# Latent attention: value products, projections and rotation dealt over a quad's ten places, split of the maxima on GpSimd

## What was changed

On TensorE the four value blocks stand at places 2, 4, 6, 8 in the order 0, 1, 3, 2 and wait for the part of the masks they need, counted by three increments a quad; block 2 is the last now. The other products are dealt over the places between: v's projection at places 0 and 3 of quad 0, transposes of xn at 5, of the split at 7; in quad 1 project at 3, the turn of y at 5, project_turned at 7; in quad 2 the output projection at 3 and 5, the transpose of the split at 7; in quad 3 project at 0, project_turned at 5. `otr` moves to place 1 of the quad after, its copy on ScalarE to place 9, normalising to place 3. GpSimd does the split of the maxima at the head of quads 0 and 2. VectorE's rotation is two steps with a semaphore each. The cosine attention, which shares the function, keeps its order.

```diff
+        PV_AT = {2: 0, 4: 1, 6: 3, 8: 2}
+            def split_maxima(b, g):                      # GpSimd
+                pool.wait_ge(S["s1_used"], UB * b + UB // 2 * (g + 1))
+                if past(2 * b + g, 1):
+                    pool.wait_ge(S["mT_ps"], 2 * b + g)
...
+                nc.gpsimd.tensor_copy(mparts[:, 0], m).then_inc(S["m_step"], 1)
+                pool.wait_ge(S["m_step"], 2 * b + g + 1)
+                nc.gpsimd.tensor_tensor(mparts[:, 1], m, mparts[:, 0], ALU.subtract).then_inc(S["m_ready"], 1)
-                    keep(pr[:, 0:4, 0:P])
+                    keep(pr[:, 0:4, 0:P]).then_inc(S["masked"], 1)
-                    keep(pr[:, 4:8, 3 * P:T])
+                    keep(pr[:, 4:8, 3 * P:T]).then_inc(S["masked"], 1)
+                    if live(i) and q == 0:
+                        split_maxima(i, 1)
+                    if live(i, -1) and q == 2:
+                        split_maxima(i + 1, 0)
+            def pv_causal(b, u, q, blk):                 # TensorE
+                pe.wait_ge(S["masked"], 3 * (4 * b + q) + (1, 2, 3, 2)[blk])
+                if blk == 0:
+                    pe.wait_ge(S["v_sb"], b + 1)
+                    if past(4 * b + q, 1):
+                        pe.wait_ge(S["o_sb"], 4 * b + q)
+                pv_blocks(b, u, q, (blk,))
-                    if n == 1 and live(i, -1):
+                    if n == 3 and live(i, -1):
                         project_v(i + 1, 1 - u, 1)
-                    if n == 4 and live(i):
+                    if n == 5 and live(i, -3):
+                        xn_t(i + 3)
+                    if n == 7 and live(i):
                         m_t(i, 1)
...
-                if live(i, 0 if q else 1):
-                    if 3 <= n < 7:
-                        pv(b, ub, qb, (n - 3,))
-                    if n == 9:
-                        otr(b, qb)
+                if n in PV_AT and live(i, 0 if q else 1):
+                    pv_causal(b, ub, qb, PV_AT[n])
+                b, qb = (i, q - 2) if q >= 2 else (i - 1, q + 2)
+                if n == 1 and live(i, 0 if q >= 2 else 1):
+                    otr(b, qb)
...
-                if n == 7 and live(i, 0 if q else 1):
+                if n == 9 and live(i, 0 if q else 1):     # ScalarE
                     o_copy(b, qb)
...
+                if latent and n == 0 and q % 2 == 0 and past(b, 1):   # VectorE, in maxima
+                    dve.wait_ge(S["m_ready"], 2 * b - 1 + q // 2)
-                    if q == 0 and live(i):
-                        split(i, 1)
-                    if q == 2 and live(i, -1):
-                        split(i + 1, 0)
...
+                if n == 3 and live(i, 0 if q >= 2 else 1):
+                    normalise(b, qb)
+                if q == 2 and n == 7 and live(i, 1):
+                    add_out(i)
-                if n == 6:
+                if n == 8:
                     if q == 0 and live(i):
                         m_copy(i, 1)
                     if q == 2 and live(i, -1):
                         m_copy(i + 1, 0)
-                    if q == 2 and n == 1:
-                        rope(i + 3, 0)
-                    if q == 3 and n == 5:
-                        rope(i + 3, 1)
+                    if q == 1 and n == 6:
+                        rope_straight(i + 3, 0)
+                    if q == 1 and n == 9:
+                        rope_turned(i + 3, 0)
+                    if q == 3 and n == 2:
+                        rope_straight(i + 3, 1)
+                    if q == 3 and n == 7:
+                        rope_turned(i + 3, 1)
```

More of the change, by code:

```diff
@@ L1041, in stacked_attention @@
             "part_ready", "store_done", "load0", "load1", "s1_ps", "s1_used", "s2_ps", "p_sb", "masked", "pv_ps", "o_sb", "otr_ps",
-            "rec_ready", "yt_ready", "yT_ps", "yT_sb", "out_ps", "out_done", "v_ps", "v_sb", "m_step", "m_ready",
+            "rec_ready", "yt_ready", "yT_ps", "yT_sb", "out_ps", "out_done", "v_ps", "v_sb", "m_step", "m_ready", "straight_ps",
             "mT_ps", "mT_sb", "mrow0", "mrow1", "qb_ready", "sum_ps", "floored", "ln_ready", "ls_ready", "sum_step")}
@@ L1180, in keep @@
                                                fill=0.0, base=0, channel_multiplier=-1)
+            def split_maxima(b, g):
+                pool.wait_ge(S["s1_used"], UB * b + UB // 2 * (g + 1))
+                if past(2 * b + g, 1):
+                    pool.wait_ge(S["mT_ps"], 2 * b + g)
+                m = mx[:, g].rearrange("p s h j -> p (s h j)")
+                nc.gpsimd.tensor_copy(mparts[:, 0], m).then_inc(S["m_step"], 1)
+                pool.wait_ge(S["m_step"], 2 * b + g + 1)
+                nc.gpsimd.tensor_tensor(mparts[:, 1], m, mparts[:, 0], ALU.subtract).then_inc(S["m_ready"], 1)
             def causal(b, q, part):
@@ L1283, in pv @@
                     return pv_blocks(b, u, q, blks)
-                if latent:
-                    pe.wait_ge(S["masked"], 4 * b + q + 1)
                 pe.wait_ge(S["p_sb"], UB * b + UQ * (q + 1))
@@ L1303, in pv_blocks @@
                         last = nc.tensor.matmul(ps_o[32 * j:32 * j + 32, blk * P:T], v[u][:, blk, 4 * q + j, :],
-                                                prob[q % 2][:, unit, col:col + width], start=blk == 0, stop=blk == TPB - 1)
-                if blks[-1] == TPB - 1:
+                                                prob[q % 2][:, unit, col:col + width], start=blk == 0, stop=blk == 2)
+                if blks[-1] == (2 if latent else TPB - 1):
                     last.then_inc(S["pv_ps"], 1)
@@ L1346, in project @@
                     pe.wait_ge(S["rope_t" if latent else "qb_ready"], 2 * b + 1)
-                last = nc.tensor.matmul(ps_b[:], weff[:, t], xnT[u][:], start=True, stop=True)
-                if not latent:
-                    last.then_inc(S["q_ps"], 1)
+                nc.tensor.matmul(ps_b[:], weff[:, t], xnT[u][:], start=True, stop=True)\
+                    .then_inc(S["straight_ps" if latent else "q_ps"], 1)
             def project_turned(b, u, t):
@@ L1387, in between @@
                         project_v(i + 1, 1 - u, 0)
-                    if n == 1 and live(i, -1):
+                    if n == 3 and live(i, -1):
                         project_v(i + 1, 1 - u, 1)
-                    if n == 4 and live(i):
+                    if n == 5 and live(i, -3):
+                        xn_t(i + 3)
+                    if n == 7 and live(i):
                         m_t(i, 1)
-                    if n == 7 and live(i, -3):
-                        xn_t(i + 3)
                 if q == 1:
-                    if n == 1 and live(i, -3):
+                    if n == 3 and live(i, -3):
                         project(i + 3, 1 - u, 0)
-                    if n == 2 and live(i, 1):
+                    if n == 5 and live(i, 1):
                         turn_y(i - 1)
@@ L1401, in between @@
                 if q == 2:
-                    if n == 4 and live(i, -1):
-                        m_t(i + 1, 0)
-                    if n == 7 and live(i, 1):
+                    if n == 3 and live(i, 1):
                         pe.wait_ge(S["yT_sb"], i)
@@ L1412, in between @@
                         project_out(0)
-                    if n == 8 and live(i, 1):
+                    if n == 5 and live(i, 1):
                         project_out(1)
+                    if n == 7 and live(i, -1):
+                        m_t(i + 1, 0)
                 if q == 3:
-                    if n == 1 and live(i, -3):
+                    if n == 0 and live(i, -3):
                         project(i + 3, 1 - u, 1)
-                    if n == 2 and live(i, -3):
+                    if n == 5 and live(i, -3):
                         project_turned(i + 3, 1 - u, 1)
                 b, qb, ub = (i, q - 1, u) if q else (i - 1, 3, 1 - u)
-                if live(i, 0 if q else 1):
-                    if 3 <= n < 7:
-                        pv(b, ub, qb, (n - 3,))
-                    if n == 9:
-                        otr(b, qb)
+                if n in PV_AT and live(i, 0 if q else 1):
[3 more added lines that the diff above has]
+                    otr(b, qb)
             def squares(b, t):
@@ L1542, in between @@
                 b, qb = (i, q - 1) if q else (i - 1, 3)
-                if n == 7 and live(i, 0 if q else 1):
+                if n == 9 and live(i, 0 if q else 1):
                     o_copy(b, qb)
-                if q == 0 and n == 8 and live(i, -1):
+                if q == 0 and n == 7 and live(i, -3):
+                    xnT_copy(i + 3, 1 - u)
+                if q == 1 and n == 0 and live(i, -1):
                     act.wait_ge(S["v_ps"], i + 2)
@@ L1550, in between @@
                         .then_inc(S["v_sb"], 1)
-                if q == 0 and n == 9 and live(i, -3):
-                    xnT_copy(i + 3, 1 - u)
-                if q == 1 and n == 4 and live(i, 1):
+                if q == 1 and n == 7 and live(i, 1):
                     turned_y(i)
```

(15 more changed lines are left out.)

## The computation

```python
x = x + 0.5 * L0_ffn(layernorm(x))
x = x + L0_attn(layernorm(x))          # the stage with tag la
...
def L0_attn(x):                        # 16 heads, head size 8
    q_lat, k_lat, v_lat = x @ Wq_down, x @ Wk_down, x @ Wv_down   # 64 wide a head
    q = concat([q_lat @ Wq_up_c, rope(q_lat @ Wq_up_e)])
    k = concat([k_lat @ Wk_up_c, rope(k_lat @ Wk_up_e)])
    v = v_lat @ Wv_up
    scores = q @ k.T / sqrt(8), causal
    return (softmax(scores) @ v) @ Wc
```

## The kernel as it stood

| | |
|---|---|
| median of 3 runs | 3446.1 us (3432.24 to 3456.34) |
| the profiled execution | 3443.58 us, span 3441.9 us |
| mean granted clock | 0.877 |
| busy over the span | PE 2859.7, DVE 2364.9, ACT 1852.8, POOL 1464.4 us |
| latent attention | about 830 to 1645 us of the span |
| steady part used below | 996 to 1491 us |

### One profiled run, no edit

One profiled execution on the slowest core, in us unless ns is written; L12 is line 12 of the kernel. 1 busy time (PEld: TensorE's weight loads), 2 busy tenths in 40 slices (PEclk: granted clock), 3 DMA queues, 4 the chain that ended last, 5 costly groups with the idle time before them and its releaser, 6 DMA issues. The chain is left out here.

```text
span 3441.9 us, 73030 instructions
## 1 busy us (share of the span) xinstructions
PE 2859.7 (83%) x24552; PEld 1877.4 (55%) x24552; DVE 2364.9 (69%) x6190; ACT 1852.8 (54%) x3771; POOL 1464.4 (43%) x1598
## 2 busy tenths in 40 slices
PE   7999998994799999999888999799595168887574
PEld 4777886773233333332476777678473135555452
DVE  5887776874788888883577777588672247776741
ACT  3776664551365656555377666456351057776430
POOL 1222336772344444432122232577355254542445
PEclk9999999996688888886899999999795579999775
DMA  2000000001322322220000000000233344553532
GB/s 77 0 0 1 0 0 1 0 0 53 78 67 75 75 69 65 74 75 2 25 1 0 1 0 0 1 0 0 69 103 62 73 113 129 131 128 95 128 89 31
DMA packets 157596, 162.91 MB, mean 47 GB/s; under 512 B 43216, under 2 KB 136016, under 8 KB 157008
## 3 DMA queue, kind: packets, MB, share of 16 engines
q1 hardware_dynamic: 148176, 152.43, 17.1%
q0 software_dynamic: 9216, 7.87, 1.7%
HBM read 84.57 MB, written 74.60 MB: 46 GB/s over the span
## 5 line engine op out<-in xcount | busy, mean ns | idle before, releaser
L1675 DVE CUSTOM_DVE_ANT_0 la_ps<-la_ps,la_tri 128x512 f32<-128x512 f32 (+3 forms) x1024 | 481.2, 514 | 143.2 <-PE la_ps L1266 135.6
L1534 ACT ACTIVATE la_prob<-la_ps 128x512 f32<-128x512 f32 x640 | 374.7, 602 | 323.8 <-PE la_ps L1277 317.2
L1179 POOL TENSOR_SCALAR_AFFINE_SELECT la_prob<-la_prob 128x512 f32<-128x512 f32 x256 | 159.4, 635 | 400.6 <-ACT la_prob L1534 400.5
L1266 PE MATMUL la_ps<-la_ks,la_qs 48*128 48x512 bf16 (+3 forms) x1024 | 272.5, 335 | 66.4 <-DVE la_mx L1675 51.8
L371 POOL TENSOR_TENSOR f2l_prob<-f2l_prob,f2l_rec 128x512 f32<-128x512 f32 x128 | 132.3, 1055 | 365.2 <-DVE f2l_rec L550 365.2
L371 POOL TENSOR_TENSOR f1l_prob<-f1l_prob,f1l_rec 128x512 f32<-128x512 f32 x128 | 133.8, 1066 | 333.8 <-DVE f1l_rec L550 333.8
L1277 PE MATMUL la_ps<-la_qs,la_ks 50*128 50x128 bf16 (+3 forms) x1024 | 261.3, 331 | 6.0 <-ACT la_prob L1534 4.5
L1303 PE MATMUL la_ps_o<-la_prob,la_v 128*32 128x512 f32 (+3 forms) x2048 | 238.2, 545 | 0.6 <-POOL la_prob L1179 0.6
L1277 PEld LDWEIGHTS la_ps<-la_qs,la_ks 50*128 50x128 bf16 x1024 | 69.7, 96 | 268.8 <-ACT la_prob L1534 147.3
L1673 DVE TENSOR_REDUCE ca_mx<-ca_ps 128x4 f32<-128x512 f32 x256 | 162.6, 680 | 48.1 <-PE ca_ps L1266 47.7
L1534 ACT ACTIVATE ca_prob<-ca_ps 128x512 f32<-128x512 f32 x256 | 140.2, 599 | 37.9 <-PE ca_ps L1277 35.9
(11 more groups left out here) (552 smaller groups left out, 8024.0 us busy)
## 6 DMA issues: line engine op xcount, KB each, us to landing
stack_image<-la_parts SPq DMA_DIRECT2D x192, 128.0 KB, 2.4
stack_image<-ca_parts SPq DMA_DIRECT2D x192, 128.0 KB, 2.3
la_qs<-stack_image SPq DMA_DIRECT2D x64, 192.0 KB, 3.4
la_ks<-stack_image SPq DMA_DIRECT2D x64, 192.0 KB, 4.3
ca_qs<-stack_image SPq DMA_DIRECT2D x64, 192.0 KB, 3.8
ca_ks<-stack_image SPq DMA_DIRECT2D x64, 192.0 KB, 4.9
gather_table<-m_xn SPq DMA_DIRECT2D x32, 256.0 KB, 2.3
gather_table<-m_pr SPq DMA_DIRECT2D x32, 128.0 KB, 2.2
```

The lines of the kernel that those rows point to most:

```text
L1179: return nc.gpsimd.affine_select(view, view, pattern=[[0, 4], [1, P]], compare_op=ALU.is_ge, fill=0.0, base=0, channel_multiplier=-1)
L1266: last = nc.tensor.matmul(bank[:, col:col + width], qs[u][rows, h // 2, qblk * P:(qblk + 1) * P], ks[u][rows, h // 2, keys], start=True, s ...
L1534: nc.scalar.activation(prob[q % 2][:, n], ps2[n % 2][:], ACT.Exp, scale=SM).then_inc(S["p_sb"], 1)
L1675: last = nc.vector.tensor_tensor_reduce(bank[:, col:col + width], bank[:, col:col + width], tri[:, T - width:T], 1.0, -BIG, ALU.add, ALU.m ...
```

## On the chip

The kernel now needs 2.6% less time.

The changed kernel takes 3358.3 us (median of 4 runs, 3347.39 to 3359.92) against 3447.0 before; the ratio is 0.974, 95% interval 0.9699 to 0.978. That is 89 us less where 77 were forecast (3369), inside the range of 3325 to 3408. The profiled execution took 3347.39 us, span 3345.6; beside the profile of before (span 3441.9) it is 96.3 us shorter.

What follows compares the result with a forecast made beforehand. VectorE was taken as nearest limit, starved by TensorE in bursts. Fifteen batches going from 45.46 to 40.3 us save 77 us, the last unchanged: 3369 us from the median 3446.1, range 3325 to 3408.

Steps and rivals of the forecast that it cites:

- DVE is starved in bursts: Latent attention stage: VectorE, the nearest limit, waits for TensorE's score products; idle to fall from 8.2 to some 4 us a batch.
- The recurrence: Rule stepping TensorE's place starts and VectorE's maxima ends through each quad; gave 39.7 us a batch at full clock.
- The clock: TensorE's clock in the stage: lower-level share to fall from 0.26 to 0.04, giving 40.3 us a batch.
- the formula: Batch time in the stage at a partly low TensorE clock: 34.3/(1 - 0.45x) + 5.4 us.
- x: Share of time TensorE's clock is at its lower level in the stage; 0.26 before, taken as 0.04 after.
- third rival: Stage slower because the clock is lost, low half the time: 49.7 us a batch, 3510 us; chance 0.05.
- The rule that I set against the change: TensorE in the stage: spreading dense work makes the clock swing; by it the sum would be the second or third rival's.
- The split: Split of the maxima moved to GpSimd: VectorE loses 1.85 us a batch, GpSimd takes 0.3 us for each operation.
- Loads of group 0: SP's queue: loads issue two places later, some 8.5 us with the copy, hidden with 1.5 us to spare.
- The last batch: Stage's last batch, without maxima: counted as unchanged, outside the 77 us of the 15 others.

Runs made afterwards that it cites:

- b_filler: Kernel before, second score product issued three times at places 1 to 3 of quads 0 and 2: 3411.7 us, ratio 0.9898.
- b_filler2: Kernel before, second score product issued three times at the places ahead of all its clock falls: 3395.3 us, ratio 0.9862.
- a_bunched_filler2: Changed kernel with value products back at places 3 to 6 and second score product repeated once at bare places: 3445.3 us, ratio 0.9996 to before.
- a_project_early: Changed kernel with one projection moved to place 9 of quad 0, its straight rotation to place 2 of quad 1: 3345.8 us, ratio 0.971 to before.
- b_pv_spread: Kernel before with only value products moved to places 2, 4, 6, 8, masks counted by part, result copy at place 8: 3455.0 us, ratio 1.0032.
- a_split_dve: Changed kernel with the split of the maxima back on VectorE at place 0 of quads 0 and 2: 3347.4 us, ratio 0.9713 to before.
- b_split_pool: Kernel before with only the split of the maxima moved to GpSimd: 3402.3 us, ratio 0.9872.
- a_early_filler: a_project_early with second score product repeated at thin places and in the last batch: 3360.2 us, ratio 0.9752 to before.

## Review

### Why the prediction was right

*DVE is starved in bursts*: right. Its idle time was to fall from 8.2 to some 4 us a batch; in the window of ten batches it is 4.1, and 3.4 of it the wait for L1281.

*The recurrence*: right, quad by quad. 39.7 us were worked out, 39.3 stand in batches without a fall; cut at VectorE's first maxima, the quads are 9.3, 10.7, 9.4 and 9.9 for 9.4, 10.8, 9.6 and 9.9. It also held for orders it was not made for: 42.3 against 42.2 (b_filler) and 42.6 (b_filler2), both with repeats that the 42.3 has not, 42.6 against 42.5 (a_bunched_filler2), 39.3 against 38.9 (a_project_early). It failed in b_pv_spread, where it has no wait for ScalarE.

*The clock*: right in its direction; the size was in part luck. The low share of 0.04 was picked between 0 and 0.26, not worked out, and the window's 0.98 is 0.04; a_split_dve, with the same places on PE, has 0.02. A fall of 3.4 us makes a batch 40.8 instead of 39.3, so 0.44 us for each us at the lower level, where the formula, with 5.4 us outside its fraction, comes to 0.39 (0.6 us for the 1.6 us of x = 0.04). The price depends on the order: in the order of before, a batch of b_filler took 42.2 us at 1.00 and 45.3 at 0.89, 0.3 us for each. By the formula the time of before (45.5 us) is reached at x = 0.32, not at the 0.34 that the third rival names. The thin stretch that is left is the end of quad 2, one of the two that were foreseen. The rule that I set against the change is that small idle gaps between groups of matmuls make the clock swing (the Trainium skill, "TensorE: Matmul & The Clock Gate", "A second HAM failure mode: psum-queue depth-cycling"). The trace agrees with it in that falls follow gaps (PE busy 2.82 of 3.40 us ahead of the one shown above). My inference, that spreading is bad, did not hold here: the spread order has 0.98 and the bunched one 0.87.

*The split*: the step that failed, though the sum does not rest on it. I wrote that DVE loses 1.85 us a batch. In the order of before it loses about that (35.6 us busy in the batch of b_split_pool shown, from 37.3), but in the changed order the split would cost it only 1.0 us, and a_split_dve shows that this time goes into DVE's waits: at the places where the split stands, DVE waits for PE anyway. GpSimd pays 0.21 and 0.25 us where I took 0.3 for each.

*Loads of group 0*: right, hidden. In the list of waits of the ten batches, PE waits for no transfer, and for no mask of GpSimd either.

*The last batch*: mis-sized. I counted it as unchanged; in the profile it is 13.0 us shorter at a higher clock. This term, with 83.6 for 15 batches where 77 were worked out, makes the 96 us of the profile. The rest of the kernel took 0.3 us more beside it. The median of all runs shows 89, so part of what the two profiles show is run to run. My remark that low stretches end by themselves within a few us does not hold in this batch: before, its clock fell within 14 us and then stayed at 0.50 to the end of the batch, with PE busy 41.7 of its 45.8 us.

Open: what decides whether the last batch keeps its clock. It took 32.8 us in the changed kernel's profile and 54.0 in a_early_filler's; I did not separate its order from the clock at which it begins. Which of the moves other than value products, rotation and split are needed was not tried either.

### What to carry to other kernels

When two engines hand units to each other through two banks, write the cost of each place and step through s(n) = max(own end, the other's end two places before): here it gave four orders at full clock to within 0.4 us of 40, and missed the one in which a third engine held PE up. Look for clumps on both sides: a clump on one engine thins the other, and where the thin one was TensorE here, the clock fell and the next clump was paid at nearly twice its price (1.93 us for a product group of 1.06). An engine that is busiest need not be the one to relieve: the split off VectorE, 1.7 us a batch, was worth 43 us in one order, and 1.0 us a batch nothing in the other.

### What the runs showed of the hardware

Redundant products can buy time: the kernel before became 1.4% faster by repeating score products in 14 places of 40 (b_filler2), where the clock of the steady window was 1.00 instead of 0.88. They do not always hold the clock: the last batch of a_early_filler, with repeats in it, took 54.0 us at a mean clock of 0.65, against 32.8 at 0.90 in the changed kernel; how much of that is the repeats and how much the clock was not separated (the kernel before took 45.8 at 0.58 without any). A busy TensorE did not by itself bring the clock back there. In the last batch of the kernel before it was busy for 10 us on end, at the lower level throughout:

```profile
1610.00:1620.00 10.00, 10.00 (x53) 3.34 (x46) 0.00 (x0) 3.65 (x8) 1.86 (x3) 0.50 0.01 2
```
